# Graph network on one core: ranks of edges from sums of threes, with the bucket one-hot held by edge

## The chip, the core and the metric

The kernel runs on one core of a Trainium2 chip. The metric is the device time of an execution in microseconds (us), here the median of three runs. The engines are TensorE (PE, matrix products, always written to PSUM), VectorE (DVE), ScalarE (ACT), GpSimd (POOL) and SyncE (SP, which starts DMAs). Each follows its own list of instructions and waits on semaphores for the others.

## The reference

There are 3125 nodes and 53125 edges (src, dst), sorted by dst, with 128 features and a weight each. Cut to what matters:

```python
def first(x, src, dst, edge_weight, weight):        # messages over the graph
    msgs = x[dst] * edge_weight[:, None]
    return segment_sum(msgs, src, 3125) @ weight
def second(x, edge_attr, dst, u, W1, ...):          # an MLP on each node
    agg = segment_sum(edge_attr, dst, 3125)
    h = concatenate([x, agg, u broadcast], axis=1)
    h = layer_norm(relu(h @ W1 + b1), g1, be1)
    h = layer_norm(relu(h @ W2 + b2), g2, be2)
    return h @ W3 + b3
x = layernorm(x + first(x, src, dst, edge_weight, L0_weight))
x = layernorm(x + second(x, edge_attr_128, ...))
```

## The kernel before

The nodes form TILES = 25 tiles of W = 125. Since dst is sorted, the edges of a tile of targets lie in one window of 128 x J = 128 x 18 edges, 18 on each partition. The kernel has two stages. The **edge stage** takes the 25 windows g one after the other; the **tile stage** then builds, for each tile, one-hot matrices from compact records, multiplies them into adjacency blocks, aggregates and runs the layers.

In the edge stage every edge of a window has a bucket (B = 26 of them: the tile of its other node; the last one takes the second half of the window's own tile) and needs its rank among the window's edges of the same bucket. One step of VectorE for window g (`window_step`, lines 682 to 718) is

- `own_count` (L687): the counts from PSUM (`base_ps`) times the one-hot `in_set` of this window;
- `set_one_hot(g + 1)` (L663): `in_set`, bucket of each edge against `bucket_no`, laid out [bucket, edge, 2], each value twice;
- the rank (L696): the maximum of `own_count` over the buckets, read with a step of J elements;
- `values` (L701): `in_set` times the four fields of each edge, [edge, bucket, field];
- `set_count(g + 1)` (L670): a running sum over the 18 edges within each bucket, 26 x 18 = 468 elements, by a scan that `scan_mask` resets at each bucket;
- `at_rank` (L708), the one-hot of the rank, and `at_node` (L711), 7 of the 18 one-hots of the node (ScalarE makes the other 11, L462 and L467).

PE's step is `count_ranks(g + 1)` (L893, L894: a strictly triangular matrix `before` times the totals of each partition, plus the identity times `count`, which gives each edge its count over all partitions), then 18 matmuls for the records (L908, `at_rank` by `values`) and 18 fp32 matmuls for the features (L917, shown as 36 in the trace). ScalarE makes its one-hots and copies the sums out (`keep_sums`: L479, L484, L488). Buffers are doubled (PAIR = 2), the edge features have four (RING = 4).

The windows come in three parts, PART_ENDS = [1, 7, 25]. The columns src, dst and weight of a part are loaded by small DMAs from the queues of SyncE and GpSimd, one loop turn a window. `prepare(part)` (lines 594 to 638, called behind step 0 and behind step 6) makes fields and buckets for all windows of a part at once, and `check(part)` (L646 to L652) counts the edges that were covered. At a new part VectorE runs prepare, one-hot, scan and check behind its step, and PE runs `count_ranks` at the end of its step.

Behind the last window PE makes three rows of biases (L926 to L928), ScalarE copies them, and GpSimd splits them into bf16 parts (L345 to L359); PE needs these in the third turn of the tile stage.

## Time and profile before

| | us |
|---|---|
| runs | 488.48, 488.52, 488.98 |
| median | 488.52 |
| profiled execution | 489.86 |
| its span, first to last instruction | 488.2 |
| PE busy | 423.6 (87%) |
| DVE busy | 425.6 (87%) |
| ACT busy | 316.3 (65%) |
| POOL busy | 55.8 (11%) |
| mean granted clock of PE, as a share of full speed | 0.952 |

One execution was recorded; all its times are us from the span's start. A line of the timeline is one group of like instructions in a row: the start of the first, the time to the end of the last, engine and source line, what is written and read with the number of partitions and elements, the count, and in brackets the idle time of the engine before it with what ended it. Instructions of one engine overlap a little at their ends, so what one costs in a row of them is the distance from start to start, which is less than its duration. A bracket is missing where there was no idle time.

### The profile page before, as it was taken

What the parts mean: (1) busy time and instruction counts of PE and PEld (TensorE: products, weight loads), DVE (VectorE), ACT (ScalarE), POOL (GpSimd) and SP (SyncE); (2) the same over time, 40 slices, a digit from 0 to 9 for tenths busy, and PEclk for the clock granted to TensorE, in tenths of its full rate; (3) what the DMA queues carried; (4) which work ended last, traced back from release to release, by engine and by line L of the source; (5) the groups of instructions that cost most, each with busy time, mean ns of one, the idle gap of its engine ahead of it and who ended that gap; (6) DMA issues with size and microseconds to landing.
All of it is one profiled execution on the core that took longest, in us unless ns stands there. A gap on an engine that the chain in (4) does not pass through costs nothing.

```text
span 488.2 us, 13030 instructions
## 1 busy us (share of the span) xinstructions
PE 423.6 (87%) x4388; PEld 399.2 (82%) x4388; DVE 425.6 (87%) x703; ACT 316.3 (65%) x852; POOL 55.8 (11%) x77
## 2 busy tenths in 40 slices
PE   0639874988888998799999999999999999999943
PEld 0529773887877888799999999999999999999931
DVE  4699999999999999999898998999899899989233
ACT  2285838688888884356666666766666676666631
POOL 5445500000000000891000000000000000000000
PEclk9969995999999999899999999999999999999975
DMA  3466636754555520000000000000000000000000
GB/s 119 116 205 204 215 112 205 278 189 172 187 187 188 189 97 0 1 1 2 2 9 5 5 7 8 5 5 5 5 5 7 9 5 5 5 5 5 13 5 16
DMA packets 17709, 34.25 MB, mean 70 GB/s; under 512 B 6795, under 2 KB 14485, under 8 KB 14485
## 3 DMA queue, kind: packets, MB, share of 16 engines
q1 hardware_dynamic: 15940, 33.53, 20.0%
q0 software_dynamic: 1312, 0.38, 0.7%
q8 instruction: 13, 0.21, 0.2%
q10 hardware_dynamic: 432, 0.03, 0.1%
q14 instruction: 12, 0.09, 0.1%
HBM read 32.33 MB, written 1.60 MB: 70 GB/s over the span
## 4 chain that ended last, share of the span: by engine, by line
PE 56%; DVE 25%; issue 9%; POOL 5%; DMA 2%; POOLq 1%; DVEq 1%; ACT 1%
PE bank L972 29%; PE bank L959 13%; DVE count L670 5%; DVE arena L708 4%; DVE arena L711 4%; DVE rank_all L696 4%; PE bank L917 3%; PE bank L1016 3%; DVE own_count L687 2%; POOL row_own L353 2%; PE bank L981 2%; PE bank L993 1%; PE bank L1014 1%; PE bank L1013 1%; PE bank L1011 1%
## 5 line engine op out<-in xcount | busy, mean ns | idle before, releaser
L972 PE MATMUL bank<-arena,x_sb 125*128 125x125 f32 x1250 | 160.4, 279 | 0.0
L972 PEld LDWEIGHTS bank<-arena,x_sb 125*128 125x128 f32 x1250 | 147.2, 192 | 2.7
L514 ACT ACTIVATE arena<-bank 125x500 f32<-125x500 f32 (+1 forms) x175 | 96.4, 559 | 78.9 <-PE bank L972 39.6
L917 PE MATMUL bank<-arena 128*128 128x125 f32 x900 | 111.2, 284 | 0.7
L917 PEld LDWEIGHTS bank<-arena 128*128 128x128 f32 x900 | 107.1, 199 | 2.6 <-issue 1.7
L743 DVE TENSOR_TENSOR arena<-arena,records 128x3328 f16<-128x3328 f16 x50 | 95.2, 1905 | 0.0
L959 PE MATMUL bank<-arena 128*128 128x125 f16 x1300 | 85.1, 220 | 3.1 <-DVE arena L743 3.1
L462 ACT ACTIVATE arena<-number,lo_now 128x125 f32<-128x125 f32 x275 | 82.4, 386 | 0.8
L959 PEld LDWEIGHTS bank<-arena 128*128 128x128 f16 x1300 | 79.6, 99 | 3.8 <-issue 3.2
L738 DVE TENSOR_TENSOR arena<-records,node_no 128x3328 f16<-128x3328 f16 x25 | 48.3, 1932 | 1.1 <-issue 0.2
L734 DVE TENSOR_TENSOR arena<-records,node_no 128x3328 f16<-128x3328 f16 x25 | 47.5, 1901 | 0.0
L908 PEld LDWEIGHTS bank<-arena 128*128 128x128 f16 x450 | 23.5, 103 | 28.4 <-issue 16.9
L908 PE MATMUL bank<-arena 128*128 128x104 f16 x450 | 27.1, 219 | 16.9 <-DVE arena L708 16.9
L467 ACT ACTIVATE arena<-arena,ones 128x1375 f32<-128x1375 f32 x25 | 36.1, 1443 | 0.8
L708 DVE TENSOR_TENSOR arena<-rank_all,rank_no 128x2304 f16<-128x2304 f16 x25 | 33.4, 1338 | 0.0
L565 ACT ACTIVATE normed<-to_norm,offset,rstd 125x128 f32<-125x128 f32 x69 | 29.2, 484 | 1.7 <-DVE offset L860 1.7
L670 DVE TENSOR_TENSOR_SCAN count<-scan_mask,in_set 128x468 f16<-128x468 f16 x26 | 29.3, 1128 | 0.1
L893 PE MATMUL bank<-count,before 128*128 128x468 f16 x26 | 10.2, 393 | 21.7 <-DVE count L670 21.7
L701 DVE TENSOR_TENSOR arena<-in_set,field 128x1872 f16<-128x1872 f16 x25 | 28.2, 1127 | 0.0
L820 DVE SCALAR_TENSOR_TENSOR agg_t<-bank,extra 128x125 f32<-128x125 f32 x25 | 7.2, 289 | 23.3 <-PE bank L972 23.3
L711 DVE TENSOR_TENSOR arena<-number,dst_lo 128x875 f32<-128x875 f32 x25 | 26.6, 1064 | 0.0
L696 DVE TENSOR_REDUCE rank_all<-own_count 128x468 f16 (+1 forms) x25 | 24.8, 992 | 0.1
(119 smaller groups left out, 440.8 us busy)
## 6 DMA issues: line engine op xcount, KB each, us to landing
arena<-in_edge_attr SPq DMA_DIRECT2D x25, 1152.0 KB, 5.2
x_sb<-in_x SPq DMA_DIRECT2D x1, 1562.5 KB
out<-result SPq DMA_DIRECT2D x25, 62.5 KB
win_src<-in_src SPq DMA_DIRECT2D x24, 9.0 KB, 2.9
win_w<-in_edge_weight POOLq DMA_DIRECT2D x24, 9.0 KB, 2.5
win_dst<-in_dst POOLq DMA_DIRECT2D x17, 9.0 KB, 3.4
dst_all<-in_dst SPq DMA_DIRECT2D x1, 207.5 KB
w_sb<-in_L_gnn_W SPq DMA_DIRECT2D x2, 64.0 KB
```

Of the source, the lines that this page charges most:

```text
L462: i = nc.scalar.activation(distance[:, j, :], node_no_f, ACT.Abs, scale=-1.0, bias=lo1_now[p][:, j:j + 1])
L514: nc.scalar.activation(adj[k][:, 0:n], adj_ps[k][0:W, 0:n], ACT.Copy).then_inc(s["adj"], 1)
L670: nc.vector.tensor_tensor_scan(count[p][:].rearrange("p b j -> p (b j)"), scan_mask[:].rearrange("p b j -> p (b j)"), in_set[p][:, :, 0], ...
L708: TT(at_rank[p], rank.rearrange("p (h c) -> p h c", c=2).unsqueeze(2).to_broadcast(halves), rank_no[:].unsqueeze(1).to_broadcast(halves), ...
L711: TT(at_node[p][:, ON_ACT:J, :], node_no_f.unsqueeze(1).to_broadcast([P, J - ON_ACT, W]), cols(dst_lo1, g)[:, ON_ACT:J].unsqueeze(2).to_br ...
L734: TT(by_pairs(tgt1h[p]), from_records(b, 1), every_node, ALU.is_equal).then_inc(s["tgt1h"], 1)
L738: TT(by_pairs(src1h), from_records(b, 0), every_node, ALU.is_equal).then_inc(s["src1h"], 1)
L743: TT(by_pairs(weighted[p][k]), by_pairs(src1h), from_records(b, 2 + k), ALU.mult).then_inc(s["weighted"], 1)
L908: i = MM(rec_ps[p][:, 0:FIELDS * B], at_rank[p][:, j // 2, :, j % 2], values[p][:, j, :], start=(j == 0), stop=(j == J - 1))
L917: i = MM(agg1_ps[p][:, 0:W], attr[k][:, j * D:(j + 1) * D], at_node[p][:, j, :], start=(j == 0), stop=(j == J - 1))
L959: i = MM(adj_ps[k][:, c * W:(c + 1) * W], tgt1h[p][:, slot, :], weighted[p][part][:, slot, 0:W], start=(part == 0), stop=(part == PARTS - 1))
L972: i = MM(agg0_ps[p][:, 0:W], rows, adj[ORDER[p][q]][:, c * W:(c + 1) * W], start=(slot == 0), stop=(slot == SLOTS - 1))
```

## The change

1. `in_set` is laid out [edge, bucket] and holds each value once: 468 elements instead of 936. `own_count` and `base_ps` are [edge, bucket] too, so the rank's maximum reads side by side.
2. The count is no longer a scan over 18 edges. PE first sums `in_set` over threes of edges with the identity (`sum_threes`, 3 matmuls of 156 columns, into the banks 6 and 7), VectorE scans these sums (26 x 6 = 156 elements, read from PSUM), and `count_ranks` repeats each scanned value for its three edges and takes off, with `minus16` (minus the identity), the edges of the three that come later: four matmuls instead of two.
3. The one-hot is made two windows ahead (AHEAD = 2), the scan one window ahead, right behind `own_count`.
4. `field` holds each value twice, so four instructions of `prepare` write twice as many elements; `values` is [edge, field, bucket], and ScalarE reads the sums in that order.
5. `prepare(2)` runs within step 5, in front of the one-hot of window 7, and `check(2)` stays behind step 6. In step 0 everything of window 1 comes behind the step, with the one-hot of window 2.
6. GpSimd writes fewer elements of `bucket_no`, and `minus16` besides.

```diff
             def set_one_hot(g, p):
                 wait_count(dve, s["values"], g - PAIR + 1)
-                wait_count(dve, s["count"], g - PAIR + 1)
-                one = bucket[:, bass.ds(g, 1), :, :].rearrange("p a j c -> p a (j c)")
-                TT(in_set[p][:].rearrange("p (b j) c -> p b (j c)", j=J), one.to_broadcast([P, B, J * 2]), bucket_no[:],
+                wait_count(dve, s["own_count"], g - PAIR + 1)
+                one = bucket[:, bass.ds(g, 1), :, :].rearrange("p a j c -> p (a j) c")
+                TT(in_set[p][:].rearrange("p j (b c) -> p j b c", c=2),
+                   one.unsqueeze(2).to_broadcast([P, J, B // 2, 2]),
+                   bucket_no[:].rearrange("p (b c) -> p b c", c=2).unsqueeze(1).to_broadcast([P, J, B // 2, 2]),
                    ALU.is_equal).then_inc(s["in_set"], 1)
             def set_count(g, p):
-                dve.wait_ge(s["in_set"], g + 1)
+                dve.wait_ge(s["sums_in"], g + 1)
                 wait_count(dve, s["base"], g - PAIR + 1)
                 nc.vector.tensor_tensor_scan(
-                    count[p][:].rearrange("p b j -> p (b j)"), scan_mask[:].rearrange("p b j -> p (b j)"),
-                    in_set[p][:, :, 0], 0.0, ALU.mult, ALU.add).then_inc(s["count"], 1)
+                    count[p][:].rearrange("p b i -> p (b i)"), scan_mask[:].rearrange("p b i -> p (b i)"),
+                    sums_ps[p][:, 0:B * JT], 0.0, ALU.mult, ALU.add).then_inc(s["count"], 1)
...
+            def sum_threes(g, p):
+                pe.wait_ge(s["in_set"], g + 1)
+                wait_count(pe, s["count"], g - PAIR + 1)
+                to = sums_ps[p][:, 0:B * JT].rearrange("p (b i) -> p i b", i=JT)
+                by_three = in_set[p][:].rearrange("p (i k) b -> p i k b", k=THREE)
+                for k in range(THREE):
+                    i = MM(to, ident16[:], by_three[:, :, k, :], start=(k == 0), stop=(k == THREE - 1))
+                i.then_inc(s["sums_in"], 1)
             def count_ranks(g, p):
                 pe.wait_ge(s["count"], g + 1)
                 wait_count(pe, s["own_count"], g - PAIR + 1)
-                to = base_ps[p][:, 0:B * J].rearrange("p (b j) -> p b j", j=J)
-                MM(to, before[:], count[p][:, :, J - 1:J].to_broadcast([P, B, J]), start=True, stop=False)
-                MM(to, ident16[:], count[p][:], start=False, stop=True).then_inc(s["base"], 1)
+                whole = base_ps[p][:, 0:B * J].rearrange("p (j b) -> p b j", b=B)
+                by_three = base_ps[p][:, 0:B * J].rearrange("p (i k b) -> p i k b", k=THREE, b=B)
+                of = in_set[p][:].rearrange("p (i k) b -> p i k b", k=THREE)
+                MM(whole, before[:], count[p][:, :, JT - 1:JT].to_broadcast([P, B, J]), start=True, stop=False)
+                MM(whole.rearrange("p b (i k) -> p b i k", k=THREE), ident16[:],
+                   count[p][:].unsqueeze(3).to_broadcast([P, B, JT, THREE]), start=False, stop=False)
+                MM(by_three[:, :, 0:2, :], minus16[:], of[:, :, 2:3, :].to_broadcast([P, JT, 2, B]), start=False, stop=False)
+                MM(by_three[:, :, 0, :], minus16[:], of[:, :, 1, :], start=False, stop=True).then_inc(s["base"], 1)
...
                 wait_count(dve, s["rec_mm"], g - PAIR + 1)
-                edge_fields = field[:, bass.ds(g * J, J), :].rearrange("p j f -> p (j f)")
-                TT(values[p].rearrange("p j (b f) -> p b j f", f=FIELDS),
-                   in_set[p][:].unsqueeze(2).to_broadcast([P, B * J, FIELDS // 2, 2]),
-                   edge_fields.unsqueeze(1).to_broadcast([P, B, J * FIELDS]), ALU.mult).then_inc(s["values"], 1)
-                if not new_part:
-                    set_count(g + 1, 1 - p)
+                by_field = [P, J * FIELDS, B // 2, 2]
+                edge_fields = field[:, bass.ds(g * J, J), :, :].rearrange("p j f c -> p (j f) c")
+                TT(values[p].rearrange("p j (f b c) -> p (j f) b c", f=FIELDS, c=2),
+                   in_set[p][:].unsqueeze(2).to_broadcast([P, J, FIELDS, B]),
+                   edge_fields.unsqueeze(2).to_broadcast(by_field), ALU.mult).then_inc(s["values"], 1)
+                if isinstance(g, int) and g + AHEAD in PART_ENDS:
+                    prepare(PART_ENDS.index(g + AHEAD) + 1)
+                if not first:
+                    set_one_hot(g + AHEAD, p)
```

How the order of the instructions moves, in the program's own listing. A row is a source line, the operation, what is written and read, its shape, and how many follow in a row. The first place is PE in a step of the second part, before (features of the step in front, then ranks, records, features):

```order
L893 MATMUL bank<-count,before 128x468
L894 MATMUL bank<-count,ident 128x468
L908 MATMUL bank<-arena 128x104 x18
L917 MATMUL bank<-arena 128x125 x18
L893 MATMUL bank<-count,before 128x468
```

and the same step now, where L921 to L925 are the ranks, L940 the records, L911 the sums of threes for two windows ahead, and L951 the features:

```order
L921 MATMUL bank<-count,before 128x26x18
L922 MATMUL bank<-count,ident 128x26x18
L924 MATMUL bank<-in_set,minus 128x6x52
L925 MATMUL bank<-in_set,minus 128x6x26
L940 MATMUL bank<-arena 128x104 x18
L911 MATMUL bank<-in_set,ident 128x6x26 x3
L951 MATMUL bank<-arena 128x125 x18
L921 MATMUL bank<-count,before 128x26x18
```

Two matmuls for the ranks became four, and three for the sums stand between records and features.

The second place is VectorE in steps 5 and 6 before, up to prepare(2), which begins with L613:

```order
L687 TENSOR_TENSOR own_count<-bank,in_set 128x468
L663 TENSOR_TENSOR in_set<-bucket,bucket_no 128x936
L696 TENSOR_REDUCE rank_all<-own_count 128x18
L701 TENSOR_TENSOR arena<-in_set,field 128x26x18x4
L670 SCALAR_TENSOR_TENSOR count<-scan_mask,in_set 128x468
L708 TENSOR_TENSOR arena<-rank_all,rank_no 128x2304
L711 TENSOR_TENSOR arena<-number,dst_lo 128x875
L687 TENSOR_TENSOR own_count<-bank,in_set 128x468
L696 TENSOR_REDUCE rank_all<-own_count 128x18
L701 TENSOR_TENSOR arena<-in_set,field 128x26x18x4
L708 TENSOR_TENSOR arena<-rank_all,rank_no 128x2304
L711 TENSOR_TENSOR arena<-number,dst_lo 128x875
```

and step 5 now: up to prepare(2), which begins with L625, and behind its last instruction L645:

```order
L700 TENSOR_TENSOR own_count<-bank,in_set 128x468
L682 SCALAR_TENSOR_TENSOR count<-scan_mask,bank 128x156
L706 TENSOR_REDUCE rank_all<-own_count 128x18
L711 TENSOR_TENSOR arena<-in_set,field 128x1872
L625 TENSOR_SCALAR dst_q<-win_dst 128x324
...
L645 SCALAR_TENSOR_TENSOR bucket<-bucket_f,valid 128x648
L673 TENSOR_TENSOR in_set<-bucket,bucket_no 128x468
L720 TENSOR_TENSOR arena<-rank_all,rank_no 128x2304
L723 TENSOR_TENSOR arena<-number,dst_lo 128x875
```

The scan moved from behind `values` to behind `own_count`, the one-hot from in front of the reduce to behind `values`, and prepare(2) from behind step 6 into step 5, in front of at_rank.

## Rows read from the trace of the kernel before

**Rows 1.** Timeline of VectorE, one step: start us, us, instruction, forms, [idle <-releaser].

```profile
108.72 0.64 DVE L687 TENSOR_TENSOR own_count<-bank,in_set 128x468 f16<-128x468 f32 x1
109.28 0.63 DVE L663 TENSOR_TENSOR in_set<-bucket,bucket_no 128x936 f16<-128x936 f16 x1
109.83 0.99 DVE L696 TENSOR_REDUCE rank_all<-own_count 128x468 f16 x1
110.74 1.12 DVE L701 TENSOR_TENSOR arena<-in_set,field 128x1872 f16<-128x1872 f16 x1
111.78 1.12 DVE L670 TENSOR_TENSOR_SCAN count<-scan_mask,in_set 128x468 f16<-128x468 f16 x1
112.82 1.33 DVE L708 TENSOR_TENSOR arena<-rank_all,rank_no 128x2304 f16<-128x2304 f16 x1
114.07 1.06 DVE L711 TENSOR_TENSOR arena<-number,dst_lo 128x875 f32<-128x875 f32 x1
115.05 0.63 DVE L687 TENSOR_TENSOR own_count<-bank,in_set 128x468 f16<-128x468 f32 x1
```

**Rows 2.** Waits of own_count (L687): who ended the idle time before it, us, times.

```profile
  PE bank L894: 1.8, 3
```

**Rows 3.** Timeline of TensorE at the start of the third part.

```profile
80.47 0.57 PE L893 MATMUL bank<-count,before 128*128 128x468 f16 x1 [5.10 <-DVE count L670]
...
81.72 1.74 PE L908 MATMUL bank<-arena 128*128 128x104 f16 x18 [0.29 <-DVE arena L708]
83.26 5.93 PE L917 MATMUL bank<-arena 128*128 128x125 f32 x36
89.02 0.36 PE L893 MATMUL bank<-count,before 128*128 128x468 f16 x1
89.22 0.36 PE L894 MATMUL bank<-count,ident 128*128 128x468 f16 x1
...
90.24 4.25 PE L917 MATMUL bank<-arena 128*128 128x125 f32 x36
94.32 0.36 PE L893 MATMUL bank<-count,before 128*128 128x468 f16 x1
```

**Rows 4.** Timeline of ScalarE, the first instruction of two steps.

```profile
25.79 0.22 ACT L458 ACTIVATE lo_now<-dst_lo 128x18 f32<-128x18 f16 x1 [9.95 <-DVE bucket L634]
...
31.14 0.23 ACT L458 ACTIVATE lo_now<-dst_lo 128x18 f32<-128x18 f16 x1
```

**Rows 5.** Chain that ended last, behind the edge stage: start us, us, what.

```profile
191.32 4.25 PE bank L917 x36
...
221.37 0.27 PE bank L993
```

**Rows 6.** The reduces L696 and L750: duration ns min/median/max, forms.

```profile
L696 DVE TENSOR_REDUCE rank_all<-own_count x25: 977/995/1003, 14.4 to 185.8; 128x468 f16 x16, 128x18 f16<-128x468 f16 x9
...
L750 DVE TENSOR_REDUCE cover<-rank_all x1: 620/620/620, 191.1 to 191.1; 128x1 f32<-128x450 f16 x1
```

**Rows 7.** Timeline of VectorE around prepare(2), with L622, a write that doubles.

```profile
56.58 1.13 DVE L701 TENSOR_TENSOR arena<-in_set,field 128x1872 f16<-128x1872 f16 x1
...
65.83 0.32 DVE L613 TENSOR_SCALAR dst_q<-win_dst 128x324 f32<-128x324 int32 x1
...
67.70 0.89 DVE L622 SCALAR_TENSOR_TENSOR field<-src_t,win_src 128x324 f16<-128x324 f16 x1
...
71.67 0.83 DVE L634 SCALAR_TENSOR_TENSOR bucket<-bucket_f,valid 128x648 f16<-128x648 f16 x1
72.54 0.65 DVE L663 TENSOR_TENSOR in_set<-bucket,bucket_no 128x936 f16<-128x936 f16 x1
```

**Rows 8.** Column loads: the last issue on the queue of GpSimd, and us to landing.

```profile
57.36 0.53 POOL L289 DMA_DIRECT2D win_dst<-in_dst  x1
...
DMA to landing us min/median/max: 1.6/3.5/7.9
```

**Rows 9.** A stretch: us, busy time of each engine, granted clock, DMA share, GB/s.

```profile
82.00:86.00 4.00, 4.00 (x30) 4.00 (x29) 4.00 (x6) 1.33 (x3) 0.00 (x0) 0.50 1.03 408
```

More of the change, by code:

```diff
@@ L160, in gnn @@
         at_rank = [carve(P, [J // 2, P * 2], F16).rearrange("p h (r c) -> p h r c", c=2) for _ in range(PAIR)]
-        values = [carve(P, [J, B * FIELDS], F16) for _ in range(PAIR)]
+        values = [carve(P, [J, FIELDS * B], F16) for _ in range(PAIR)]
         at_node = [carve(P, [J, W]) for _ in range(PAIR)]
@@ L223, in gnn @@
         names = """iota number rank_no ones before ident zeroed eps dst_in sampled below below_n start_sum start_f start bucket_end node_no
-            x_in weights_in u_rep ones_bf row_mm row row_steps setup checked in_set count base own_count rank at_rank values at_node lo1_now distance at_node_act
+            x_in weights_in u_rep ones_bf row_mm row row_steps setup checked in_set sums_in count base minus own_count rank at_rank values at_node lo1_now distance at_node_act
             rec_mm agg1_mm records agg1 cover cover_sum flag_f flag
@@ L321, in _ @@
                                     pattern=[[-1, P]], channel_multiplier=1).then_inc(s["ident"], 1)
+            nc.gpsimd.memset(minus16[:], 0.0).then_inc(s["minus"], 1)
+            pool.wait_ge(s["minus"], 1)
+            nc.gpsimd.affine_select(out=minus16[:], in_=minus16[:], compare_op=ALU.not_equal, fill=-1.0, base=0,
+                                    pattern=[[-1, P]], channel_multiplier=1).then_inc(s["minus"], 1)
             pool.wait_ge(s["start"], 1)
@@ L597, in prepare, with twice @@
                 c, fc = slice(low, high), slice(low * J, high * J)
-                f = [field[:, fc, k].rearrange("p (t j) -> p t j", j=J) for k in range(FIELDS)]
+                f = [field[:, fc, k, 0].rearrange("p (t j) -> p t j", j=J) for k in range(FIELDS)]
                 n = [n_setup * part]
+                both = [P, (high - low) * J, 2]
+                def twice(array):
+                    return array.rearrange("p t j -> p (t j)").unsqueeze(2).to_broadcast(both)
                 def done(instruction):
@@ L632, in prepare @@
                 ready()
-                both = [P, (high - low) * J, 2]
-                done(STT(bucket[:, c].rearrange("p t j c -> p (t j) c"),
-                         bucket_f[:, c].rearrange("p t j -> p (t j)").unsqueeze(2).to_broadcast(both), 1.0,
-                         valid[:, c].rearrange("p t j -> p (t j)").unsqueeze(2).to_broadcast(both), ALU.add, ALU.mult))
+                done(STT(bucket[:, c].rearrange("p t j c -> p (t j) c"), twice(bucket_f[:, c]), 1.0, twice(valid[:, c]),
+                         ALU.add, ALU.mult))
                 ready()
@@ L643, in check @@
                 c, fc = slice(low, high), slice(low * J, high * J)
-                f = [field[:, fc, k].rearrange("p (t j) -> p t j", j=J) for k in range(FIELDS)]
+                f = [field[:, fc, k, 0].rearrange("p (t j) -> p t j", j=J) for k in range(FIELDS)]
                 TT(exact[:, c], f[2], f[3], ALU.add).then_inc(s["checked"], 1)
@@ L713, in window_step @@
                     .then_inc(s["at_node"], 1)
-                if new_part:
-                    prepare(PART_ENDS.index(g + 1) + 1)
-                    set_one_hot(g + 1, 1 - p)
-                    set_count(g + 1, 1 - p)
+                if first:
+                    prepare(1)
+                    set_one_hot(1, 1)
+                    set_count(1, 1)
+                    set_one_hot(2, 0)
+                if isinstance(g, int) and g + 1 in PART_ENDS:
                     check(PART_ENDS.index(g + 1) + 1)
@@ L899, in window_step @@
                 p = k % PAIR
-                new_part = isinstance(g, int) and g + 1 in PART_ENDS
-                if not new_part:
+                first = isinstance(g, int) and g == 0
+                if not first:
                     count_ranks(g + 1, 1 - p)
@@ L910, in window_step @@
                 i.then_inc(s["rec_mm"], 1)
+                if not first:
+                    sum_threes(g + AHEAD, p)
                 pe.wait_ge(s["at_node"], g + 1)
@@ L919, in window_step @@
                 i.then_inc(s["agg1_mm"], 1)
[L920 to L921 removed]
+                if first:
+                    sum_threes(1, 1)
+                    count_ranks(1, 1)
+                    sum_threes(2, 0)
             edge_windows(pe, window_step)
```

58 lines of the change are left out of this document (30 added, 28 removed).

## The prediction

> **What bounds the kernel now.** The busy shares of the page name no bound: VectorE (DVE) and TensorE (PE) both stand at 87%. So I read the edge stage, the first 196 us, by the timeline of each engine. In one window step VectorE runs seven instructions back to back [rows 1]: own_count 0.56 us from start to start, one-hot 0.55, rank reduce 0.90, values 1.04, scan 1.04, at_rank 1.25, at_node 0.98, together 6.32. In the whole stage it waits for PE only 1.8 us [rows 2]. PE has spare time: where it runs without a pause, one step lasts 5.30 us (89.02 to 94.32) [rows 3], namely ranks and records 1.22 (89.02 to 90.24) and features 4.08 (90.24 to 94.32); in this stretch it does not wait for VectorE, in the others it does, since VectorE's step is the longer. ScalarE (ACT) needs 5.35 us for a step (25.79 to 31.14) [rows 4]. So VectorE bounds the windows at 6.32, PE stands 1.0 below it, ScalarE a little below PE.
>
> What ends the stage is the last feature group at 191.32 + 4.25 = 195.57; the row matmul, a ScalarE copy and 24 us of GpSimd (POOL) work follow it as a chain until PE goes on at 221.37 [rows 5]. None of that is touched, so the stage's gain is the end of that feature group moved, one for one. Nothing in the second stage changes but the order in which ScalarE reads the record sums, off this chain.
>
> **VectorE after the change.** Seven instructions again. The scan covers 156 elements instead of 468: from L687 and L711 an instruction has about 0.07 fixed, so a third of the scan's 0.97 gives 0.07 + 0.32 = 0.39; it now reads fp32 from a PSUM bank, as own_count does at the pace of L711, which reads SBUF (both 1.03 ns an element), so I add nothing (bounds 0.39 and 0.60). The one-hot writes 468 elements, not 936: 0.07 + 0.24 = 0.31 if it keeps its 0.51 ns an element, as at_rank has (2304 in 1.25) with the same pattern of pairs under a repeated middle dimension. The reduce reads own_count contiguously: L696 takes 0.98 to 1.00 for 468 elements read 36 bytes apart, L750 takes 0.62 for 450 contiguous ones [rows 6], so 0.90 falls to 0.55 (bounds 0.55 and 0.90). Values, at_rank, at_node and own_count keep their element counts. Sum: 0.56 + 0.39 + 0.55 + 1.04 + 0.31 + 1.25 + 0.98 = 5.08. With both upper bounds it is 5.64.
>
> **PE after the change.** It gains three matmuls of 156 columns (sums of threes), one of 312 and one of 156 with minus16: 936 columns. L893 and L894 do 468 columns in 0.20, so 0.40 more, and their weight loads (0.10) lie under the matmul before, as L894's does. 5.30 + 0.40 = 5.70. That is above VectorE's 5.08 and ScalarE's 5.35: **PE becomes the bound**, and 0.6 of the 1.24 us that VectorE gives up per window buys nothing. It also makes the exact VectorE prices unimportant, up to 5.64.
>
> The new waits. VectorE's scan waits for sums_in, and reduce, values and at_rank are queued behind it. The sums are issued behind the records matmuls, in front of the 4.08 us of features, so the wait ends during the features: after it come scan, reduce, values, one-hot and at_rank, 3.5 us, still inside features plus ranks (4.9). PE's sums wait for a one-hot that VectorE issued before at_rank, which PE had waited for already. So neither costs in the steady run; PE handoffs of 0.05 each would cost 1 us over the stage.
>
> **The stall at the second part.** prepare(2) moves from behind step 6 to inside step 5, in front of at_rank(5). In this trace it begins at 65.83 with no wait [rows 7]. Its data cannot come earlier than the column loads: GpSimd issues the last at 57.36 whatever VectorE does, and loads of this kind land 3.5 us later by the median (1.6 to 7.9) [rows 8]. I take 61.0 (bounds 59.0, and 65.8, when they had certainly landed). VectorE is done with values(5) at 57.6 already in this trace, and will be no later, so it waits there for data and all that was gained in steps 1 to 5 is lost. Its length is 6.71 (65.83 to 72.54). The four writes of field double to 648 elements: at 1.03 ns for an added element each adds 0.33, together 1.3; at the pace of L622 (0.89 for 324 elements, so some 0.74 more) three of them add 2.2 and the copy L619, which is quicker, 0.4: 2.6. The low end is 0, since L634 writes 648 elements in 0.83, no longer than these take for 324. I take +2.0, nearer to their own pace, because the same kinds of operands are read. prepare(2) ends at 61.0 + 8.7 = 69.7. Then one-hot(7) 0.31, at_rank(5) 1.33 and 0.12 to PE: records(5) starts at 71.5. The check moves behind step 6 and lies beside PE work.
>
> PE has then stood idle for over ten microseconds. After an idle 5.1 us [rows 3] its granted clock was 0.50, the 1.2 GHz level [rows 9], and records and features took 1.54 and 5.76 (81.72 to 83.26 to 89.02) [rows 3]. I take the same, and 0.36 for the sums: 71.5 + 1.54 + 0.36 + 5.76 = 79.2. Then 19 windows (6 to 24) at 5.70: 108.3, which is 187.5, plus 0.1 by which the last group ends later than a next one would start. **The stage ends at 187.6 instead of 195.57: 8.0 us less.** The profiled execution took 489.86 us, so the like of it would take 481.9; the median of the runs is 488.52 and gives 480.5. Within this case: landing -2.0 to +4.8, prepare -2.0 to +0.6, clock not dropping -2.9, handoffs up to +2: likely 477 to 484.
>
> The first part: one-hot(1) and scan(1) now have a trip to PE between them (some 0.5 us) but are shorter by 0.9. Any difference ends in the wait for data.
>
> **Rivals.**
>
> *Stepped PSUM writes cost PE time (ends slower).* Every matmul of the trace writes its columns side by side; L911 now writes them 24 bytes apart, L921 and L922 104 bytes apart, 3 x 156 + 2 x 468 = 1404 columns in a window. No row shows such a write. A column costs 0.43 ns (468 in 0.20). If each of these took twice that, a window pays 0.60 more and the pace is 6.30: 19 x 0.60 = 11.4, total 488.5 - 8.0 + 11.4 = 491.9, slower. It decides from 8.0/19 = 0.42 us a window. The nearest row of a stepped access is L696's read: 0.98 against 0.62 for the contiguous one, 1.7 ns an element; at that price per column the window pays 1.8, total 515. For it: the VectorE row shows that steps cost on some access; against: it is a read of SBUF by another engine, and L893, which reads one element 18 times with a step of 36 bytes, takes 0.36, the same as L894 with its contiguous reads. The full column rate is therefore my value, but with no row of such a write the two prices keep 0.30 of the chance.
>
> The Trainium skill, "Advanced Engine Details and Errata", Memory Cachelines, speaks against the change: PSUM has 8-byte lines and any non-contiguous access pattern significantly slows matmuls. No run shows it yet; by it the total would be 492 or more. The same section wants two hits on each 16-byte SBUF line, and with that L696 against L750 agrees.
>
> *VectorE loses its fast rate in values* (its operands change from pairs per bucket to rows of 26): 1872 elements at 1.03 ns instead of 0.53 add 0.94, VectorE 6.02, and the end comes 19 x 0.32 = 6 us later: 486.5. Against: at_rank has pairs with a repeated middle dimension and keeps the rate.
>
> *The change does part of it*: handoffs or a part of the stepped price, 0.1 to 0.35 a window on PE: 482.5 to 487.
>
> *Better than forecast*: the data lands at 59 and the field writes add nothing: 476.
>
> **Chances.** Forecast 0.50; part of the price on PE 0.09; twice the time for a stepped column 0.22; the dearer step 0.08; values at half rate 0.05; better 0.04; within 0.2% by some mix 0.02. The range has to take in the forecast and the twofold rival and leave out only the dearer step and the better end: 477 to 494. A measurement of this kernel can tell about 0.2%, 1 us, from no change. Faster by more: 0.50 + 0.09 + 0.04 and most of the values case, 0.66; slower by more: 0.22 + 0.08, 0.30; within: 0.04.
>
> **What would show it.** In the new profile, between 85 and 185 us: starts of the first feature matmul 5.7 apart, VectorE idle about 0.6 a window and put down to PE, L921 and L922 0.20 from start to start (0.40 would be the rival). The duration of the scan near 0.46, the reduce 0.64, the one-hot 0.40. prepare(2) starts near 61 behind an idle time that a column load ended. PE's clock 0.50 near 72 to 76. The row matmul begins near 187.6. The prediction is wrong if L921 is slow, if the column loads land late, or if VectorE is busy throughout.

## The result and the profile after

| | before | after |
|---|---|---|
| median, same chip (us) | 488.75 (487.91 to 490.56, 6 runs) | 491.22 (490.51 to 492.57, 6 runs) |
| ratio, 95% interval | | 1.0048 [1.0026, 1.0070] |
| profiled execution, its span | 489.86, 488.2 | 491.06, 489.4 |
| PE busy | 423.6 (87%) | 440.3 (90%) |
| DVE busy | 425.6 (87%) | 400.2 (82%) |
| ACT busy | 316.3 (65%) | 316.3 (65%) |

The changed kernel is slower by 0.5%. The forecast said 8 us faster. The time lies within the range given, which reached from clearly faster to clearly slower, and close to what the first rival asked for, 491.9. VectorE did get idle time, and PE did become the bound; but PE's step is not 5.70 us.

First the windows of both kernels, the steady part of the edge stage. Columns: us, busy time and instructions of PE, PE's weight loads, VectorE, ScalarE, GpSimd, then PE's granted clock, DMA share, GB/s. Before:

```profile
84.00:190.00 106.00, 95.02 (x933) 86.12 (x931) 105.25 (x116) 87.52 (x257) 0.00 (x0) 0.99 0.49 177
```

and after, in a stretch of the same length:

```profile
80.00:186.00 106.00, 106.00 (x1042) 96.21 (x1039) 92.12 (x122) 92.78 (x273) 0.18 (x1) 1.00 0.53 190
```

VectorE was busy 105.25 of 106 us and is now busy 92.12; PE went from 95.02 to the whole of it. One step of PE in the timeline of the kernel after, the answer to [rows 3]:

```profile
96.76 0.56 PE L921 MATMUL bank<-count,before 128*128 128x468 f16 x1
97.11 0.60 PE L922 MATMUL bank<-count,ident 128*128 128x468 f16 x1
97.53 0.32 PE L924 MATMUL bank<-in_set,minus 128*128 128x312 f16 x1
97.69 0.23 PE L925 MATMUL bank<-in_set,minus 128*128 128x156 f16 x1
97.76 0.98 PE L940 MATMUL bank<-arena 128*128 128x104 f16 x18
98.58 0.56 PE L911 MATMUL bank<-in_set,ident 128*128 128x156 f16 x3
98.94 4.22 PE L951 MATMUL bank<-arena 128*128 128x125 f32 x36
102.99 0.56 PE L921 MATMUL bank<-count,before 128*128 128x468 f16 x1
```

No line has a bracket: PE waits for nobody. A step lasts 6.23 us (96.76 to 102.99), not 5.70. L921 takes 0.35 from start to start (96.76 to 97.11) and L922 0.42, for the 468 columns that L893 and L894 did in 0.20 each; the three sums L911 take 0.36 (98.58 to 98.94) for 468 columns. L924 and L925, whose columns lie side by side in rows of 26, take 0.16 and 0.07, 468 columns in 0.23, which is near the full rate. So the lines whose writes are stepped (each column lands some bytes behind the last instead of next to it) cost about twice the price of a column, and the two with side-by-side writes don't.

VectorE in the same step, against [rows 1]:

```profile
97.95 0.65 DVE L700 TENSOR_TENSOR own_count<-bank,in_set 128x468 f16<-128x468 f32 x1 [0.16 <-PE bank L925]
99.18 0.48 DVE L682 TENSOR_TENSOR_SCAN count<-scan_mask,bank 128x156 f16<-128x156 f16 x1 [0.58 <-PE bank L911]
99.57 0.61 DVE L706 TENSOR_REDUCE rank_all<-own_count 128x468 f16 x1
100.10 1.12 DVE L711 TENSOR_TENSOR arena<-in_set,field 128x1872 f16<-128x1872 f16 x1
101.73 0.40 DVE L673 TENSOR_TENSOR in_set<-bucket,bucket_no 128x468 f16<-128x468 f16 x1 [0.50 <-DVE arena L711]
```

The scan is 0.48 long, the reduce 0.61 (it was 0.99), the one-hot 0.40 (it was 0.63): all as forecast. Most of the time that they give back stands in the brackets, where VectorE waits for the sums, L911; the last bracket is the one-hot waiting for `values`, whose input it overwrites. Over the whole kernel VectorE waits for the sums (us, times, longest)

```profile
DVE count L682 <- PE bank L911: 14.4, 23, 1.1
```

and 4.9 us more for the ranks, against 1.8 us behind L894 in [rows 2].

The stall at prepare(2), against [rows 7]; first VectorE:

```profile
56.44 1.12 DVE L711 TENSOR_TENSOR arena<-in_set,field 128x1872 f16<-128x1872 f16 x1
62.77 0.33 DVE L625 TENSOR_SCALAR dst_q<-win_dst 128x324 f32<-128x324 int32 x1 [5.20 <-DMA win_dst<-in_dst]
...
64.62 0.83 DVE L634 SCALAR_TENSOR_TENSOR field<-src_t,win_src 128x648 f16<-128x648 f16 x1
...
69.68 0.40 DVE L673 TENSOR_TENSOR in_set<-bucket,bucket_no 128x468 f16<-128x468 f16 x1
```

then PE, which waits for the at_rank that is queued behind it:

```profile
71.41 1.74 PE L940 MATMUL bank<-arena 128*128 128x104 f16 x18 [10.92 <-DVE arena L720]
72.94 0.98 PE L911 MATMUL bank<-in_set,ident 128*128 128x156 f16 x3
73.64 4.61 PE L951 MATMUL bank<-arena 128*128 128x125 f32 x36
78.08 0.56 PE L921 MATMUL bank<-count,before 128*128 128x468 f16 x1
```

VectorE is done with values(5) at 57.6, waits 5.2 us for the data of the column loads and starts at 62.77, 3.1 us before the kernel before did (65.83). prepare is 6.91 long (62.77 to 69.68). Records(5) start at 71.41. And the end of the stage, against [rows 5], with the row matmul L962 behind the last features:

```profile
192.33 4.22 PE L951 MATMUL bank<-arena 128*128 128x125 f32 x36
196.48 0.38 PE L962 MATMUL bank<-w1u_sb,u_rep 17*3 17x128 f32 x2
```

The row matmul starts at 196.48, where 187.6 was forecast; before it started at 195.50. From 78.08 it is 19 steps of 6.23. What follows is as long as it was: 292.9 us from this row to the end of the span, 292.7 before.

### The profile page after: what moved, and what is told of

Its sections match the earlier page's. It is cut to its first block, busy times and chain, and to the rows that moved or that the text cites. A ratio compares the mean times of both kernels' runs of the same rounds, so it can differ in the third digit from the quotient of the medians.

```text
span 489.4 us, 13331 instructions
## 1 busy us (share of the span) xinstructions
PE 440.3 (90%) x4521; PEld 413.2 (84%) x4521; DVE 400.2 (82%) x704; ACT 316.3 (65%) x852; POOL 54.0 (11%) x79
## 4 chain that ended last, share of the span: by engine, by line
PE 77%; issue 7%; POOL 5%; DVE 4%; POOLq 3%; DMA 2%; ACT 1%; DVEq 0%
PE bank L1008 29%; PE bank L951 16%; PE bank L995 13%; PE bank L940 4%; PE bank L1052 3%; POOLq L291 2%; POOL row_own L361 2%; PE bank L1017 2%; PE bank L911 2%; PE bank L921 2%; PE bank L922 2%; PE bank L1029 1%; PE bank L1050 1%; PE bank L1049 1%; DMA win_dst<-in_dst 1%
## 5 line engine op out<-in xcount | busy, mean ns | idle before, releaser
L951 PE MATMUL bank<-arena 128*128 128x125 f32 x900 | 107.6, 279 | 0.0
L951 PEld LDWEIGHTS bank<-arena 128*128 128x128 f32 x900 | 106.4, 197 | 0.1
L940 PE MATMUL bank<-arena 128*128 128x104 f16 x450 | 26.9, 218 | 16.8 <-DVE arena L720 16.8
L940 PEld LDWEIGHTS bank<-arena 128*128 128x128 f16 x450 | 24.3, 103 | 18.6 <-DVE arena L720 17.7
L682 DVE TENSOR_TENSOR_SCAN count<-scan_mask,bank 128x156 f16<-128x156 f16 x26 | 12.4, 478 | 14.4 <-PE bank L911 14.4
L496 ACT ACTIVATE agg<-bank 128x125 f32 (+1 forms) x25 | 6.9, 275 | 26.6 <-PE bank L951 26.6
L1052 PE MATMUL bank<-w_sb,turned 128*125 128x128 f32 x100 | 20.7, 293 | 2.1 <-ACT turned L538 1.3
```

The lines of the kernel that those rows point to most:

```text
L940: i = MM(rec_ps[p][:, 0:FIELDS * B], at_rank[p][:, j // 2, :, j % 2], values[p][:, j, :], start=(j == 0), stop=(j == J - 1))
L951: i = MM(agg1_ps[p][:, 0:W], attr[k][:, j * D:(j + 1) * D], at_node[p][:, j, :], start=(j == 0), stop=(j == J - 1))
L1052: last = MM(to, turned[:, i - 1, :], (w2_sb, w3_sb)[i - 2][:], start=False, stop=True)
```

## The experiments

Each block shows the edit against the kernel after, unless it says before. Times are medians with lowest and highest, ratios are against the kernel before on the same chip. The kernel after and most variants ran on different chips, so differences between their medians are good to some 0.7 us; that is how far those by the ratios lie from them.

There are two theories of the doubled price of L911, L921 and L922. W: the **stepped write** to PSUM costs it, and PE can read in steps for nothing. R: PE pays for stepped **reads** too, so that turning the order of the columns gains nothing or loses.

**1 to 3. The writes side by side, the reads stepped.** The order of the columns of a matmul is free; what is not stepped on the one side is stepped on the other. unit_sums turns the three sums:

```diff
-                to = sums_ps[p][:, 0:B * JT].rearrange("p (b i) -> p i b", i=JT)
-                by_three = in_set[p][:].rearrange("p (i k) b -> p i k b", k=THREE)
+                to = sums_ps[p][:, 0:B * JT].rearrange("p (b i) -> p b i", i=JT)
+                by_three = in_set[p][:].rearrange("p (i k) b -> p b k i", k=THREE)
```

> The changed kernel, but the three sums matmuls write their 156 columns side by side and read the one-hot stepped instead (156 bytes apart). Theory W (a column written with a step into PSUM costs PE about twice, reading with a step costs nothing): the three matmuls fall from 0.36 to 0.20 us a window, PE's step from 6.22 to 6.07, the total by some 3 us, to 488. Theory R (a step costs wherever it is, on the side that is read too): 0.36 or more, total 491 or more. Theory D (the pattern's number of dimensions costs, not the step): as the changed kernel, 491.

unit_ranks turns the two matmuls of 468 columns:

```diff
-                whole = base_ps[p][:, 0:B * J].rearrange("p (j b) -> p b j", b=B)
+                whole = base_ps[p][:, 0:B * J].rearrange("p (j b) -> p j b", b=B)
...
-                MM(whole.rearrange("p b (i k) -> p b i k", k=THREE), ident16[:],
-                   count[p][:].unsqueeze(3).to_broadcast([P, B, JT, THREE]), start=False, stop=False)
+                MM(by_three, ident16[:],
+                   count[p][:].rearrange("p b i -> p i b").unsqueeze(2).to_broadcast([P, JT, THREE, B]), start=False, stop=False)
```

> The changed kernel, but the two matmuls of 468 columns write side by side and read count with a step of 12 bytes instead. Theory W: they fall from 0.35 and 0.41 us to 0.20 each, PE's step from 6.22 to 5.86, the total by 7 us to 484. Theory R: no gain, 491 or more. Theory D: 491.

and unit_all has both edits.

> Both edits together: no matmul writes with a step. Theory W: PE's step 5.70 us, the total 10 us below the changed kernel, about 481 against 488.5 before (what I had forecast for the change itself). Theory R: 491 or more. A third theory, that VectorE's hand-overs to PE bound the step and not PE's work: the step stays near 6.2.

| | median (us) | ratio, 95% | L911 x3 | L921 | L922 |
|---|---|---|---|---|---|
| after | 491.22 | 1.0048 [1.0026, 1.0070] | 0.36 | 0.35 | 0.42 |
| unit_sums | 500.74 (500.62 to 501.15) | 1.0251 [1.0227, 1.0274] | 0.85 | 0.35 | 0.41 |
| unit_ranks | 500.34 (499.92 to 501.03) | 1.0248 [1.0222, 1.0273] | 0.36 | 0.62 | 0.62 |
| unit_all | 509.07 (508.23 to 509.41) | 1.0416 [1.0391, 1.0442] | 0.85 | 0.61 | 0.63 |

All three got slower; W alone wanted 488 for unit_sums. The timeline of PE in unit_sums:

```profile
101.43 1.02 PE L911 MATMUL bank<-in_set,ident 128*128 128x156 f16 x3
102.28 4.20 PE L951 MATMUL bank<-arena 128*128 128x125 f32 x36
```

and in unit_ranks:

```profile
97.74 0.80 PE L921 MATMUL bank<-count,before 128*128 128x468 f16 x1
98.36 0.81 PE L922 MATMUL bank<-count,ident 128*128 128x468 f16 x1
```

The sums, read with each edge 156 bytes from the last, take 0.85 for 468 columns, 1.8 ns a column; the ranks, read 12 bytes apart, 0.62, 1.3 ns. So a stepped **read** by PE costs as well, and more than the stepped write (0.36, 0.8 ns). So the second half of W fell, and R holds. Whether the write costs anything at all, these three can't say: they took one step away and put a dearer one in. The times add up: 19 windows times 0.49 more are 9.3 us for unit_sums (measured 9.5, by the ratios 9.9), 19 times 0.47 are 8.9 for unit_ranks (9.1 and 9.8).

**4. probe_columns.** Seven spare matmuls of 416 columns in the kernel before, of different patterns, into an unused bank.

> The kernel before with seven extra matmuls of 416 columns in every window of the loop, written to a bank that nobody reads: both sides contiguous (first and last), both with a step of 2 elements, written with a step of 26 words, written in pairs 26 words apart, read with a step of 26 elements (52 bytes), written with a step of 8 words. Theory W: 0.18 us from start to start for the contiguous ones and the stepped read, 0.36 or a little less for the writes with a step of 2, 8 and 26; the pairs tell whether two neighbours are enough (0.18) or not (0.36). Theory R: the stepped read 0.36 too. The total is longer than before, since the extra work (1.8 us a window) exceeds PE's spare 1.0.

One execution, 509.16 us. All seven stood on one source line, so the trace gives them as one group of 2.28 us. That is more than seven at the full rate (7 x 0.17 = 1.2), but which of them was dear it can't tell, and one of them stepped on both sides. It leaves the question open; the next experiment takes the patterns apart.

**5. probe_steps.** Twelve matmuls in the kernel before, each on a line of its own, each stepped on one side only, all from the same fp16 source. The first four, and the first two of the reads:

```diff
+                nc.tensor.matmul(to, ident16[:], src, start=True, stop=True)
+                nc.tensor.matmul(by(to, 2), ident16[:], two(src, 2), start=True, stop=True)
+                nc.tensor.matmul(by(to, 6, 414), ident16[:], two(src, 6, 414), start=True, stop=True)
+                nc.tensor.matmul(by(to, 26), ident16[:], two(src, 26), start=True, stop=True)
...
+                nc.tensor.matmul(two(to, 2), ident16[:], by(src, 2), start=True, stop=True)
+                nc.tensor.matmul(two(to, 3, 414), ident16[:], by(src, 3, 414), start=True, stop=True)
```

> The kernel before with twelve extra matmuls of 414 or 416 columns in every window, each on a line of its own, written to a bank that nobody reads. Written with a step of 2, 6 and 26 words and read side by side; written in pairs 26 words apart; read with a step of 2, 3, 6 and 26 elements of 2 bytes and written side by side; read in pairs 52 bytes apart; read in runs of 8 elements. Theory W2 (a step costs on both sides, on the written side about 1.8 times, on the read side three to four times once each element lies on another 16 bytes): contiguous 0.18 us, writes 0.31 to 0.37 whatever the step, the pairs written 0.18 to 0.25; reads with a step of 2 and 3 elements 0.18 to 0.3, with a step of 6 0.55, with 26 0.55 to 0.75, in runs of 8 0.2. Rival: only the dimension count matters, then all stepped ones alike. The first windows show the same at the lower clock level.

One execution, 554.44 us. Rows of the timeline of PE; the contiguous one is L901 (and L912, the last):

```profile
132.26 0.34 PE L901 MATMUL bank<-window_no,ident 128*128 128x416 f16 x1
132.43 0.51 PE L902 MATMUL bank<-window_no,ident 128*128 128x416 f16 x1
132.74 0.55 PE L903 MATMUL bank<-window_no,ident 128*128 128x414 f16 x1
133.09 0.55 PE L904 MATMUL bank<-window_no,ident 128*128 128x416 f16 x1
133.44 0.38 PE L905 MATMUL bank<-window_no,ident 128*128 128x416 f16 x1
133.66 0.35 PE L906 MATMUL bank<-window_no,ident 128*128 128x416 f16 x1
...
134.11 0.71 PE L908 MATMUL bank<-window_no,ident 128*128 128x414 f16 x1
134.65 0.88 PE L909 MATMUL bank<-window_no,ident 128*128 128x416 f16 x1
135.35 0.53 PE L910 MATMUL bank<-window_no,ident 128*128 128x416 f16 x1
```

From start to start:

| line | pattern | us |
|---|---|---|
| L901, L912 | both sides contiguous | 0.17 |
| L902 | write, each fp32 column 8 bytes on | 0.31 |
| L903 | write, 24 bytes on (L911's step in the kernel after) | 0.35 |
| L904 | write, 104 bytes on (L921's step) | 0.35 |
| L905 | write in pairs of columns | 0.22 |
| L906 | read, each fp16 element 4 bytes on | 0.18 |
| L907 | read, 6 bytes on | 0.27 |
| L908 | read, 12 bytes on | 0.54 |
| L909 | read, 52 bytes on | 0.70 |
| L910 | read in pairs of elements | 0.35 |
| L911 | read in runs of eight | 0.20 |

This separates the two sides. A **stepped write costs twice**, 0.35 against 0.17, whether the step is 24 or 104 bytes, and pairs of columns are nearly free. A stepped read costs from nothing (4 bytes) to four times (52 bytes), with the same number of dimensions in the pattern, so the price isn't that of a longer pattern. An estimate fits all the read rows: about 1.7 ns for each new piece of 16 bytes that the read enters, where that is more than the columns themselves take. A step of 52 bytes enters one an element (0.70 for 416), 12 bytes three for four elements (0.54 for 310), 6 bytes three for eight (0.27 for 155), the pairs one for two (0.35 for 208), 4 bytes one for four (0.18 for 104, no more than the columns need). By it the reads of experiments 1 and 2 cost 0.80 and 0.60; measured were 0.85 and 0.62.

At the lower clock level a stepped write costs twice as well. In this stretch of the same kernel the granted clock was 0.50 (the row of the stretch 34 to 35 us; the clock is third from the end):

```profile
34.00:35.00 1.00, 1.00 (x4) 0.34 (x3) 1.00 (x2) 0.99 (x4) 0.54 (x1) 0.50 0.22 33
```

and the writes took

```profile
33.95 0.55 PE L901 MATMUL bank<-window_no,ident 128*128 128x416 f16 x1
...
35.60 0.98 PE L904 MATMUL bank<-window_no,ident 128*128 128x416 f16 x1
```

The contiguous L901 is 0.55 long and L904 0.98; from start to start L901 takes 0.35 and L902 to L904, which begin at 34.30, 34.91 and 35.60, 0.61, 0.69 and 0.69 (the clock was 0.50 from 35 to 36 as well).

A stepped read behaves otherwise. unit_sums has one behind its idle time at prepare(2), with the clock at 0.50:

```profile
72.86 1.05 PE L911 MATMUL bank<-in_set,ident 128*128 128x156 f16 x3
...
73.00:74.00 1.00, 1.00 (x6) 0.70 (x5) 0.05 (x1) 0.41 (x2) 0.00 (x0) 0.50 0.38 95
```

It is 1.05 long against 1.02 at full clock, and from start to start 0.87 (the features begin at 73.73) against 0.85. unit_all has 0.87 at this place too. So the price of a stepped write follows PE's clock, and that of this stepped read doesn't.

**6. flat_columns: the changed kernel without a stepped write.** Is the step all that is wrong with the forecast? Same instructions, same numbers of columns, every column written side by side. This kernel leaves out the right order: sums and counts land in the wrong places, so its ranks and its output are wrong, and the limit on the rank that would stop it (128) is lifted, an edit not shown here. It serves for the time alone:

```diff
-                to = sums_ps[p][:, 0:B * JT].rearrange("p (b i) -> p i b", i=JT)
+                to = sums_ps[p][:, 0:B * JT].rearrange("p (i b) -> p i b", b=B)
...
-                whole = base_ps[p][:, 0:B * J].rearrange("p (j b) -> p b j", b=B)
+                whole = base_ps[p][:, 0:B * J].rearrange("p (b j) -> p b j", j=J)
```

> The changed kernel with the same matmuls and the same column counts, but the sums and the two long rank matmuls read and write side by side, so that the counts come out in the wrong places (the ranks are not computed rightly, and the overflow flag's bound is lifted so that the run goes the same way). If the step is the whole of what was missing from the forecast: PE's step 5.70 us, total 10 us below the changed kernel, 480 to 481. If hand-overs cost as well, more than that: up to 486. If VectorE or the data at the second part bound it: 491 as before.

Measured 482.40 (482.37 to 482.80), ratio 0.9867 [0.9847, 0.9887]. The timeline of PE, one step, then the end of the stage:

```profile
90.02 0.36 PE L921 MATMUL bank<-count,before 128*128 128x468 f16 x1
90.21 0.43 PE L922 MATMUL bank<-count,ident 128*128 128x468 f16 x1
...
91.50 0.37 PE L911 MATMUL bank<-in_set,ident 128*128 128x156 f16 x3
91.72 4.22 PE L951 MATMUL bank<-arena 128*128 128x125 f32 x36
95.77 0.36 PE L921 MATMUL bank<-count,before 128*128 128x468 f16 x1
...
187.92 0.38 PE L962 MATMUL bank<-w1u_sb,u_rep 17*3 17x128 f32 x2
```

L921 takes 0.19 now, the three sums 0.22, a step 5.75, and the stage ends at 187.9. The step of the columns is worth 0.48 a window, 8.6 us of the stage and 8.8 us of the time (491.22 to 482.40). The stage's end is 0.3 from the forecast 187.6: the stepped writes are what was missing from it. (482.40 is still 1.9 above the forecast time; where that comes from is said under the sum below.)

**7 and 8. Can one have both?** bucket_major keeps the sums of threes but goes back to the layouts of before ([bucket, edge] twice, values by bucket), with the three edges of a sum 6 apart instead of neighbours. Then all matmuls of 468 columns write side by side, and `count` is read in runs of six neighbours, `in_set` in runs of six 4 bytes apart:

```diff
-                by_three = in_set[p][:].rearrange("p (i k) b -> p i k b", k=THREE)
+                by_three = in_set[p][:, :, 0].rearrange("p (b k i) -> p b k i", k=THREE, i=JT)
...
-                MM(whole.rearrange("p b (i k) -> p b i k", k=THREE), ident16[:],
-                   count[p][:].unsqueeze(3).to_broadcast([P, B, JT, THREE]), start=False, stop=False)
+                MM(by_three, ident16[:], count[p][:].unsqueeze(2).to_broadcast([P, B, THREE, JT]), start=False, stop=False)
...
-                nc.vector.tensor_reduce(rank, own_count[:], AX.X, ALU.max).then_inc(s["rank"], 1)
+                nc.vector.tensor_reduce(rank, own_count[:].rearrange("p b j -> p j b"), AX.X, ALU.max).then_inc(s["rank"], 1)
```

> Sums of threes, scan of a third and two windows ahead as in the changed kernel, but one-hot, counts, fields and values laid out as before ([bucket, edge], the one-hot twice), and a three is made of edges 6 apart, so that every long matmul writes side by side and reads runs of 6 elements. VectorE's step is then 0.56 + 0.39 + 0.90 + 1.04 + 0.55 + 1.25 + 0.98 = 5.67, PE's 5.30 + 0.40 = 5.70 if reading runs costs nothing: total 480 to 483, faster than both. If reads with a step of 4 bytes in runs cost PE twice, its step is 6.0 and the total 487.

Measured 486.71 (486.35 to 487.58), ratio 0.9963 [0.9950, 0.9976]: better than before, short of the expected. PE alone would need 5.79 a step, as this one shows from L917 (the ranks) to L917:

```profile
77.09 0.36 PE L917 MATMUL bank<-count,before 128*128 128x468 f16 x1
...
82.88 0.36 PE L917 MATMUL bank<-count,before 128*128 128x468 f16 x1
```

But VectorE's step in the third part is 5.92, from own_count to own_count, 133.51 to 139.43, of which this is the first part:

```profile
133.51 0.64 DVE L696 TENSOR_TENSOR own_count<-bank,in_set 128x468 f16<-128x468 f32 x1
...
134.46 0.97 DVE L703 TENSOR_REDUCE rank_all<-own_count 128x468 f16 x1
135.35 1.12 DVE L707 TENSOR_TENSOR arena<-in_set,field 128x1872 f16<-128x1872 f16 x1
136.61 0.65 DVE L671 TENSOR_TENSOR in_set<-bucket,bucket_no 128x936 f16<-128x936 f16 x1
```

The reduce over steps is back at 0.97 and the one-hot of 936 elements at 0.65, and between values and the one-hot, which overwrites what values reads, lie 1.26 from start to start where the expected sum had 1.04: 0.14 is a gap, and the overlap of 0.09 is gone. So the bound lies at VectorE again, by a little.

bucket_major_p8 also moves the border of the second part from 7 to 8 windows (PART_ENDS = [1, 8, 25], and BETWEEN, which spreads the column loads of the third part, from 8 to 7 in its first place), so that prepare(2) is wanted one step later and its data has landed.

> The same with one window more in the second part (PART_ENDS 1, 8, 25), so that prepare(2) stands in step 6, when its data has landed. The wait for the column loads (5.2 us in the changed kernel's trace) goes, the first windows start some 1.5 us later: 3 to 4 us below bucket_major. If the wait only moves elsewhere (PE stands idle through prepare(2) anyway), the same as bucket_major.

Measured 482.62 (482.29 to 483.00), ratio 0.9867 [0.9847, 0.9887], 4.1 us below bucket_major. PE's idle time at prepare(2) is 6.14 instead of 10.67 us. **This is the fastest version with the right output**, 1.3% below the kernel before.

**9 and 10. Was the reading of before right?** In the kernel before, before_pe_load adds two spare matmuls of 416 contiguous columns to each window; before_dve_load makes own_count twice.

```diff
+                for _ in range(2):
+                    MM(banks[6][:, 0:416], ident16[:], window_no[:].rearrange("p t j -> p (t j)")[:, 0:416], start=True, stop=True)
```

> The kernel before with two extra matmuls of 416 columns, side by side, in each of the 25 windows: 0.35 us more for PE, into a bank that nobody reads. If VectorE bounds the windows and PE has 1.0 us to spare, as I read the profile: nothing steady, at most 1 us in the stretches at the lower clock, 488.5 to 489.5. If PE bounds them already: 25 x 0.35 = 9 us more, 497.

```diff
+                TT(spare[:], base_ps[p][:, 0:B * J].rearrange("p (b j) -> p b j", j=J),
+                   in_set[p][:, :, 0].rearrange("p (b j) -> p b j", j=J), ALU.mult)
```

> The kernel before with own_count's instruction twice in each of the 25 windows (the first into a tile that nobody reads): 0.56 us more for VectorE. If VectorE bounds the windows: 24 or 25 times 0.56, 13 to 14 us more, 502. If PE bounds them: little. Together with the run beside it this says whose time counts before the change.

before_pe_load: 489.00 (487.73 to 490.11), ratio 1.0005 [0.9989, 1.0022]. 0.35 us of PE in each window cost nothing, and behind them PE still waits 0.39 for at_rank:

```profile
106.31 1.00 PE L910 MATMUL bank<-arena 128*128 128x104 f16 x18 [0.39 <-DVE arena L708]
```

before_dve_load: 501.57 (501.52 to 501.73), ratio 1.0266 [1.0249, 1.0283]: 0.56 more on VectorE in each of 25 windows would be 14 at most, and the time rose by 12.7. So VectorE bounded the kernel before, and PE had room; both readings stand.

**11 and 12. The stall alone.** after_p8 is the kernel after with the same border and loads as bucket_major_p8, before_p8 the kernel before with them.

> The changed kernel with one window more in the second part, so that prepare(2) stands in step 6 instead of step 5. If the wait for the column loads at prepare(2) (5.2 us in its trace) is on the path: 3 to 5 us less than the changed kernel, 486 to 488, less what the later start of the second part costs. If PE's idle time there is set by something else: 491.

> The kernel before with the same one window more in the second part. Its prepare(2) did not wait for data, so nothing is won there, and the second part starts later by one more turn of the column loads: 0 to +2 us, 488.5 to 490.5. If it gains as much as the others, the part boundary and not the wait was the reason.

after_p8: 486.47 (485.44 to 487.14), ratio 0.9949 [0.9930, 0.9968], 4.8 us below after. before_p8: 489.77 (489.16 to 490.24), ratio 1.0018 [1.0008, 1.0028]. PE in after_p8:

```profile
73.44 1.74 PE L940 MATMUL bank<-arena 128*128 128x104 f16 x18 [5.35 <-DVE arena L720]
```

PE's wait fell from 10.92 to 5.35, and VectorE begins prepare(2) at 65.09 without a wait for data. The kernel before does not gain from this, since there prepare(2) began without a wait; the changed kernel comes to it 5 us too early.

## Why the prediction was wrong

It forecast 480.5; 491.22 was measured. The step that failed is the PE term, 5.30 + 0.40 = 5.70, and in it the choice "The full column rate is therefore my value": the 1404 columns written in steps cost about twice that rate, and the step came to 6.23. Point by point:

- **VectorE bounds before, PE has room**: right (experiments 9 and 10).
- **VectorE's new step**: right. Scan 0.48, reduce 0.61, one-hot 0.40, values still 1.12 long; an instruction overlaps the next by about 0.09, which gives the forecast distances, except behind values: there the one-hot waits, and the distance is up to 1.63 (100.10 to 101.73) and not 1.04. VectorE was not the bound, so this cost nothing here. That values would lose its fast rate did not happen.
- **PE becomes the bound**: right, without a gap in the whole stretch from 80 to 186 us.
- **PE's step of 5.30 + 0.40 = 5.70**: wrong, 6.23. Against the forecast, L921 has 0.15 more, L922 0.22, the three sums 0.16, L924 with L925 0.03, and the features 0.03 less: together 0.53, times 19 windows 10.0 us. The twofold rate for the 1404 stepped columns would have been the rival's 0.60; flat_columns gave 0.48 back. The remaining 0.05 is about what L922 has too much there: it takes 0.26 though it writes side by side (90.21 to 90.47). It reads each scanned value three times over; L918 of bucket_major reads the same `count` six values in a row, three times, and takes 0.20.
- **The argument that decided it** was that L893 reads one element 18 times as fast as L894 reads side by side. That row shows a repeated **read** and says nothing of a stepped write. The row that leaned the other way, L696's stepped read, was set aside because another engine makes it; in probe_steps PE pays for stepped reads too. With no row of the disputed operation in the trace, the two prices deserved more than 0.30 of the chance.
- **The stall at prepare(2)**: the sum was right by two misses that cancel. The data landed at 62.8, not 61.0 (inside the bounds; GpSimd issued the last load at 57.42); prepare was 6.91 long, not 8.7, since the doubled writes of field cost nothing: L634 writes 648 elements in 0.83, where L622 took 0.89 for 324 [rows 7]. The row that gave the low end was the right one to take. Records(5) began at 71.41 against 71.5. So the close agreement is luck. That the gain of the first steps is lost here was right: flat_columns, with the shorter step, waits 12.83 instead of 10.92 and begins records(5) at 71.50.
- **The low clock behind it**: half right. Two rows of the stretches of the kernel after, with the granted clock third from the end:

```profile
72.00:73.00 1.00, 1.00 (x15) 1.00 (x13) 0.88 (x2) 0.00 (x0) 0.00 (x0) 0.50 0.44 111
74.00:75.00 1.00, 1.00 (x9) 1.00 (x9) 1.00 (x3) 0.00 (x0) 0.00 (x0) 0.78 0.38 95
```

  The clock was at 0.50, the 1.2 GHz level, behind the idle time, but rose within the features, so they took 4.44 and not 5.76. The sums took 0.70 and not 0.36: half the clock and a stepped write. Together the next step began at 78.08, not 79.2: 1.1 us earlier. How soon the clock rises again is not fixed: the same features took 5.06 in flat_columns and 5.81 in unit_sums, and what decides it these runs don't show. By the prediction's own rows, a clock that does not drop is worth 2.6 and not 2.9 (7.66 against 0.83 + 0.20 + 4.08).
- **The sum**: 187.6 + 10.0 - 1.1 = 196.5, and the row matmul began at 196.48. Against the 195.50 of before that is 1.0 later; the profiled executions differ by 1.2, the medians by 2.5. The other 1.3 is in the choice of execution: the profiled one of before lies 1.1 above the median of its runs, that of after 0.2 below. The forecast took the 8.0 off the median while its rows came from the slower execution; why executions of one kernel differ by this much is not shown.
- **The rival** "twice the time for a stepped column" is what happened; its point of decision, 0.42 us a window, was passed by 0.11. That its total, 491.9, comes so close is partly luck: its 11.4 us for the step were 10.0. The dearer price of 1.7 ns, from VectorE's stepped read, is not that of a stepped write (0.8), but it is what PE pays for a read 52 bytes apart (0.70 for 416). The Trainium skill, "Advanced Engine Details and Errata", Memory Cachelines, has PSUM lines of 8 bytes and non-contiguous patterns that slow matmuls. The trace agrees: 0.31 already for a step of 8 bytes, and 0.22 for pairs, which fill a line. The two hits on each 16-byte SBUF line that the prediction takes from the same section of the Trainium skill are not enough for PE: its reads of pairs 52 bytes apart took 0.35 against 0.17.

## What to carry to other kernels

Before moving work to TensorE because it "has room", write down for each new matmul which side of it is stepped, and by how many bytes: one fp32 column in PSUM per step costs twice, one fp16 element read more than 4 bytes from the last up to four times, and turning the order of the columns only shifts the step from one side to the other. The layout has to be chosen so that the written side runs in pairs or longer and the read side finds four elements or more in each 16 bytes (edges 6 apart instead of neighbours came close to it here: three sums in 0.27). And when a faster engine reaches a load earlier than its data lands, the gain up to there is lost: move the border together with the change; here it was worth 4.8 us with the change, and without it the kernel got 0.2% slower.

## What the runs showed that was not expected

- Pairs are enough on the write side (0.22 for 416 columns against 0.17), not on the read side (0.35); there, runs of eight are (0.20), and a step of 4 bytes is free (0.18).
- A stepped PSUM write costs the same factor at both clock levels: 0.35 against 0.17 at full clock, 0.69 against 0.35 at half. The read with 156 bytes between elements costs the same time at both, 0.85 and 0.87; beside 468 columns read and written side by side that is 4.3 times the price at full clock (0.20) and 2.4 times at half (0.37, [rows 3]).
- On VectorE a write of twice as many elements can be free: prepare's field writes with pairs of equal values take 0.83, as long as the single ones that lie 8 bytes apart (0.89).
